# A new planned order of work, and keys projected apart from queries and values, in a four-layer transformer kernel

## The chip, the cores and the metric

The kernel runs on the eight cores of one Trainium2 chip. Every core runs the same program on its own data, and the cores don't talk to one another. A core has TensorE (PE, matrix multiplication), VectorE (DVE), ScalarE (ACT), GpSimd (POOL) and SyncE (SP, which here issues all transfers). The metric is device time in microseconds (us) of the slowest core. Three runs of the kernel before took 488.80, 489.29 and 489.64 us; the median is 489.29.

## The reference

The input is two sequences of 512 tokens with 144 channels, and a condition vector for each. Four transformer layers follow one another. All have 16 heads of 9 channels and an MLP of 576 hidden channels, and each takes shift, scale and gate vectors from the condition. Cut to what matters:

```
mod = silu(c) @ W_ada + b_ada                 # six vectors a layer
h   = norm(x) * (1 + scale) + shift
q, k, v = split(h @ W_qkv + b_qkv)
q, k = norm each head                         # layers 1 (RMS) and 3 (mean, variance, gains)
o   = softmax(q k^T / 3) v ;  x = x + gate * (o @ W_proj + b)
h   = norm(x) * (1 + scale) + shift
x   = x + gate * MLP(h)                       # layer 2: four experts, the top two weighted
```

Heads attend over all 512 tokens of a sequence. The norm of layer 1 is an RMS norm, the others subtract the mean.

## The kernel before

Each core holds one sequence as four tiles of 128 tokens, rolled so that its own tile is tile 0, and computes all of layers 0 to 2. In layer 3 it needs queries for tile 0 alone, but keys and values for all four tiles, so tile 3 must have passed layer 2 before layer 3's attention can be completed.

The steps of a tile in a layer are these. `var` and `xn` normalise; `xT` turns the tile over PE, and ACT applies shift and scale, into `hT`. `qkv` and `qkv_tail` (lines 979 and 982) project: two matmuls in float32, over 128 channels and over the 16 that are left and the bias, of 432 columns (queries, keys, values; 288 where there are no queries) into the PSUM bank WIDE. ACT then copies from it (lines 1115 to 1123). In layers 1 and 3 `head_var` sums the squares of each head on VectorE (line 1359), and POOL raises them to the power -1/2 (line 1461), first for keys, then for queries (`head_rstd_q`); `heads_k` and `heads_q` multiply (lines 1369 to 1373). `split_k` (VectorE) and `split_q` (POOL) write keys and queries as three bfloat16 parts each (lines 1382 to 1393, 1469 to 1474). `turn_k` or `rows_k` turns the keys on PE (line 1005); `spread_d` and `spread_a`, or a DMA, put them into `k_rows`. `rows_q` does the same for queries.

Attention is computed twice over: `max` steps (PE line 866, VectorE line 1218) make scores and take the maximum of each row; `max_split` and `max_rows` write the maxima as two rows of the queries by DMA, so that the second product of scores (`exp`, PE line 886) has them subtracted already and ACT can take the exponential straight from PSUM (line 1045). `pv` (line 903) weighs the values. Tiles 0 and 1 (tile 0 in layer 3) do this in an early part over the first keys and a late part over the rest; the early outcome is kept in `o_early` (line 1251), scaled (`scale_early`, line 1243) and added to the late one. Then come `proj`, a norm, and the MLP: `fc1` into WIDE (lines 828 and 829), `inner`, tanh and `outer` (lines 1335 and 1102) for the GELU, `fc2_a` and `fc2` (line 966) into the bank DVEB. In layer 2 this is done for each of four experts e, and VectorE accumulates each fc2 with its weight into `acc` (lines 1345 and 1347), which frees DVEB.

PSUM has eight banks. MAXB are two for maxima and turned keys, KEYB two for `exp`, `rows_q` and `spread_a`, WIDE one for `qkv` and `fc1`, DVEB one for what VectorE reads, ACTB one for what ACT reads.

The order of instructions on each engine is not written by hand. `dependencies()` lists the parts of all steps, each on one engine, and what each waits for. `plan()` gives each part a rank, which is the longest way from it to the end by the planned durations `PARTS`, adds a head start by kind (`HEAD_START`), and then walks through planned time: whenever an engine is free it takes, of the parts whose inputs are there and whose bank is spare, the most urgent one:

```
rank[p] = length[p] + max([rank[n] + gap(p, n) for n in before[p]], default=0)
...
return rank[part] + HEAD_START.get(part[0][0], 0.0)
...
if best is None or urgent(part) > urgent(best):
    best = part
```

Each engine then executes its list strictly in that order, with semaphores. In the list of dependencies only the last expert of a tile leads on:

```
last_fc2 = put(("fc2", *s), (("fc2_a", *s), "PE"))
return put(("add", l, t), last_fc2, last(("gate", l, 1)))
```

Where the plan expects PE to idle, `turn_on` (line 810) puts dummy matmuls, one per 0.45 us of the planned idle time, up to eight. SP's list has the transfers of rows and maxima, and loads of later weights behind them.

## Time and profile before

| | |
|---|---|
| median of three runs | 489.29 us |
| the profiled execution | 487.94 us, of which the slowest core's span is 486.2 us |
| spans of the eight cores | 478.1 to 486.2 us |
| PE busy (weight loads, beside it) | 419.0 us, 86% (296.4 us, 61%) |
| VectorE busy | 316.0 us, 65% |
| ACT busy | 252.1 us, 52% |
| POOL busy | 82.1 us, 17% |
| mean granted PE clock of the slowest core | 0.931 |

The profile is one execution, on the slowest core. A matmul in float32 shows as two records. Busy shares are means over stretches with different limits: the dummy matmuls (36.5 us of PE's busy time) count as busy, and a matmul's end is modelled. What limits a stretch is read from the order of time and from what each engine waited for there.

### The profile page before, as it was taken

Reading aid. Unit: us, or ns where it says so; the run is one execution under the profiler, and the core shown is the slowest. Engines: PE = TensorE matmul, PEld = TensorE weight load, DVE = VectorE, ACT = ScalarE, POOL = GpSimd, SP = SyncE. Lnnn points to the kernel's source line nnn. Section 1 sums busy time; section 2 is a strip of 40 time slices with the busy share of each in tenths; the row PEclk is TensorE's granted clock in tenths of the full one; section 3 lists DMA queues with packets and bytes.
Section 4 is the critical chain, followed back from the end, with each engine's and each line's share of the span. In section 5 each row is a group of like instructions: output and inputs, shape, how many; then the busy total and the mean of one; then the engine's idle time right before and its main releaser. Section 6 shows DMA issues by size and latency. Waiting matters only on the chain.

```text
span 486.2 us, 11344 instructions; the slowest of 8 cores (478.1 to 486.2 us)
## 1 busy us (share of the span) xinstructions
PE 419.0 (86%) x4323; PEld 296.4 (61%) x4323; DVE 316.0 (65%) x854; ACT 252.1 (52%) x583; POOL 82.1 (17%) x102
## 2 busy tenths in 40 slices
PE   6769999999968699889987988969999997878665
PEld 3337656876746466567754744658787874736333
DVE  7684887675367668787548657885767554683531
ACT  6423767456734554557842744535667752425232
POOL 2343000005535520000101000000003600200200
PEclk8975999798998988999999997989999999997999
DMA  6122140600120600000030101000000110000000
GB/s 155 54 57 70 29 138 2 226 2 5 30 85 2 184 15 17 2 2 2 8 94 15 30 21 38 2 2 1 2 2 2 29 57 2 28 0 3 0 2 6
DMA packets 11787, 17.29 MB, mean 36 GB/s; under 512 B 2060, under 2 KB 10553, under 8 KB 11586
## 3 DMA queue, kind: packets, MB, share of 16 engines
q1 hardware_dynamic: 11735, 16.58, 11.7%
q8 instruction: 35, 0.57, 0.5%
q14 instruction: 17, 0.14, 0.1%
HBM read 8.64 MB, written 0.07 MB: 18 GB/s over the span
## 4 chain that ended last, share of the span: by engine, by line
PE 63%; DVE 16%; ACT 9%; issue 6%; DMA 2%; SPq 2%; POOL 1%; ACTq 0%; DVEq 0%; POOLq 0%
PE ps L903 10%; PE ps L886 8%; PE ps L828 8%; PE ps L866 8%; PE ps L829 8%; PE ps L966 6%; DVE mx L1218 6%; PE ps L810 3%; DVE hid L1335 3%; ACT probs L1045 3%; PE ps L979 2%; PE ps L982 2%; PE ps L913 1%; DMA k_rows<-k_flat 1%; DMA q_rows<-mx_moving 1%
## 5 line engine op out<-in xcount | busy, mean ns | idle before, releaser
L1218 DVE TENSOR_REDUCE mx<-ps 128x2 f32<-128x512 f32 (+3 forms) x212 | 137.2, 676 | 29.6 <-PE ps L866 27.6
L1045 ACT ACTIVATE probs<-ps 128x512 f32<-128x512 f32 x208 | 115.0, 590 | 56.0 <-PE ps L886 53.1
L866 PE MATMUL ps<-k_rows,q_rows 128*128 128x256 bf16 (+4 forms) x320 | 79.8, 329 | 11.5 <-DVE mx L1218 6.9
L886 PE MATMUL ps<-q_rows,k_rows 128*128 128x128 bf16 x832 | 76.3, 230 | 7.9 <-DMA q_rows<-mx_moving 3.7
L886 PEld LDWEIGHTS ps<-q_rows,k_rows 128*128 128x128 bf16 x832 | 58.5, 103 | 30.2 <-ACT probs L1045 11.2
L1456 POOL TENSOR_TENSOR rstd<-mv,half 128x1 f32<-128x1 f32 x29 | 16.0, 550 | 287.9 <-DVE mv L1282 235.4
L903 PE MATMUL ps<-probs,v_unit 128*32 128x128 f32 x1664 | 63.3, 283 | 1.3 <-ACT probs L1045 1.0
L1335 DVE SCALAR_TENSOR_TENSOR hid<-hid,hid_x 128x640 f32<-128x640 f32 x50 | 40.8, 821 | 22.4 <-ACT hid L1097 17.0
L810 PE MATMUL ps<-identb 128*128 128x512 bf16 x112 | 36.5, 415 | 19.1 <-DVE mx L1218 6.2
L828 PE MATMUL ps<-hT,main 128*128 128x128 f32 x250 | 50.5, 284 | 1.2 <-ACT hid L1097 0.5
L903 PEld LDWEIGHTS ps<-probs,v_unit 128*32 128x32 f32 x1664 | 42.1, 112 | 14.8 <-issue 7.0
L866 PEld LDWEIGHTS ps<-k_rows,q_rows 128*128 128x128 bf16 (+1 forms) x320 | 26.5, 103 | 37.7 <-DVE mx L1218 22.8
L829 PE MATMUL ps<-hT_tail,tail 128*128 128x128 f32 x250 | 48.8, 277 | 0.0
L1461 POOL TENSOR_TENSOR hrstd<-hvar,half 128x16 f32<-128x16 f32 x13 | 38.1, 2932 | 55.8 <-DVE hvar L1361 55.4
L966 PE MATMUL ps<-main,hid 128*128 128x144 f32 x250 | 41.2, 315 | 4.3 <-DVE hid L1335 3.8
L828 PEld LDWEIGHTS ps<-hT,main 128*128 128x128 f32 x250 | 38.9, 194 | 6.6 <-ACT hT_tail L1069 2.9
L966 PEld LDWEIGHTS ps<-main,hid 128*128 128x128 f32 x250 | 36.3, 210 | 9.2 <-DVE hid L1335 7.2
L829 PEld LDWEIGHTS ps<-hT_tail,tail 128*128 128x128 f32 x250 | 38.5, 194 | 0.0
L1096 ACT ACTIVATE hid_x<-ps 128x512 f32<-128x512 f32 x25 | 14.9, 596 | 31.8 <-PE ps L829 31.8
L1067 ACT ACTIVATE hT<-ps,mod 128x128 f32<-128x128 f32 x29 | 13.3, 459 | 31.5 <-PE ps L825 30.7
L810 PEld LDWEIGHTS ps<-identb 128*128 128x128 bf16 x112 | 9.8, 100 | 31.4 <-DVE mx L1218 7.9
L1102 ACT ACTIVATE hid<-hid 128x640 f32<-128x640 f32 x25 | 18.4, 735 | 16.2 <-DVE hid L1335 16.1
(173 smaller groups left out, 521.7 us busy)
## 6 DMA issues: line engine op xcount, KB each, us to landing
q_rows<-q_flat SPq DMA_DIRECT2D x39, 108.0 KB
k_rows<-k_flat SPq DMA_DIRECT2D x30, 108.0 KB
main<-in_main SPq DMA_DIRECT2D x1, 2666.0 KB, 9.3
main<-in_main SPq DMA_DIRECT2D x3, 720.0 KB, 6.2
ada<-in_ada SPq DMA_DIRECT2D x3, 432.0 KB
main<-in_main SPq DMA_DIRECT2D x4, 216.0 KB
q_rows<-mx_moving SPq DMA_DIRECT2D x40, 4.0 KB
ada<-in_ada SPq DMA_DIRECT2D x1, 288.0 KB
```

Of the source, the lines that this page charges most:

```text
L810: pe.matmul(ps[:, bank], identb[:], identb[:].unsqueeze(1).broadcast_to([P, NT, P]), start=True, stop=True)
L828: pe.matmul(o, lhs, rhs, start=True, stop=False)
L829: return pe.matmul(o, lhs_tail, rhs_tail, start=False, stop=True)
L866: last = pe.matmul(bank[:, i * width:(i + 1) * width], q_rows[0:rows, t, first_head + i], k_rows[l % 2][0:rows, kts[0]:kts[-1] + 1, first_ ...
L886: last = pe.matmul(bank[:, i * P:(i + 1) * P], k_rows[l % 2][:, kt, g * G + i], q_rows[:, t, g * G + i], start=True, stop=True)
L903: last = pe.matmul(ps[OC * i:OC * (i + 1), OUTB, g * P:(g + 1) * P], v_unit[l % 2][:, kt, g * G + i, :], probs[:, slot, i, :], start=(kt = ...
L966: last = pe.matmul(ps[:, DVEB, 0:C], hid[:, hidden_buffer(l, t, e), c, :], w["w2"][:, e, c, :], start=(c == 0), stop=(c == FC - 1))
L1045: act.activation(flat(probs[:, n % RING]), ps[:, KEYB + bank % 2], ACT.Exp).then_inc(key_read, 1)
L1102: act.activation(m, m, ACT.Tanh, scale=2 * GELU_SCALE).then_inc(hid_tanh, 1)
L1218: dve.tensor_reduce(mx[:, t, part, first_head:first_head + count], scores, AX.X, ALU.max).then_inc(max_read, 1)
L1335: dve.scalar_tensor_tensor(out=m, in0=m, scalar=1.0, in1=flat(hid_x[:, b]), op0=ALU.add, op1=ALU.mult).then_inc(hid_inner if kind == "inne ...
L1461: signal(pool.tensor_tensor(hrstd[:, heads], hvar[:, heads], half[:].broadcast_to([P, H]), ALU.pow), k_rstd if kind == "head_var" else q_r ...
```

## The change

It has three parts.

The plan. The planned durations and head starts are new. A part that frees a full bank now takes on the urgency of the most urgent PE part that waits for that bank (`asked`). Passing on PE between bfloat16 and float32 steps costs 0.09 in the plan (`SWITCH`). From the second expert on, `fc2_a` depends on the accumulation of the expert before.

The projection. `qkv` projects the keys alone (144 columns) into a KEYB bank, where it stands in one line with the exponentials; ACT copies (and in layers 1 and 3 squares) them from there. `qkv_tail` projects queries and values (288 columns, or 144 values) into WIDE. In layers 0 and 2 ACT now copies keys and scaled queries in float32 too, so `split_k` and `split_q` read SBUF, and POOL, not VectorE, subtracts the queries' first part. WIDE is freed by ACT's last copy.

The variances. Keys and queries have a reduce and an add each, with semaphores of their own. In layer 3 the keys' gain is multiplied into the queries' gain once, and `heads_k` loses its second product.

```diff
-    "qkv": (("PE", 0.75),), "qkv_tail": (("PE", 0.75), ("ACT", 0.9)),
-    "qkv_side": (("PE", 0.75),), "qkv_side_tail": (("PE", 0.75), ("ACT", 0.9)),
-    "head_var": (("DVE", 0.75), ("POOL", 2.95)), "head_rstd_q": (("POOL", 2.95),),
...
+    "qkv": (("PE", 0.6), ("ACT", 0.45)), "qkv_tail": (("PE", 0.95), ("ACT", 0.6)),
+    "qkv_side": (("PE", 0.6), ("ACT", 0.45)), "qkv_side_tail": (("PE", 0.95), ("ACT", 0.6)),
+    "head_var": (("DVE", 0.55), ("POOL", 2.95)), "head_rstd_q": (("DVE", 0.55), ("POOL", 2.95)),
...
-    "max": (("PE", 0.23), ("DVE", 0.66)), "max_early": (("PE", 0.18), ("DVE", 0.52)),
+    "max": (("PE", 0.23), ("DVE", 0.66)), "max_early": (("PE", 0.23), ("DVE", 0.65)),
...
+LANDS = {"load": 12.0, "max_rows": 1.3, "rows_q": 2.2, "rows_k": 2.2}
...
-    "rows_q": -15, "spread_d": 3, "spread_a": 3, "turn_k": 3, "split_q": -7, "heads_q": -15, "mods": -22, "gate": 36, "turn_early": -1,
-    "max_rows": 14, "fc1_last": 1, "fc1_a": 25, "fc1_b": 1, "inner": 1, "outer": 1, "fc2_a": 7, "fc2": 1, "add":
-    1, "xn": -2, "var": -6, "head_rstd_q": -10, "exp": -11, "pv": -17, "pv_early": -17, "pv_late": -17, "oT": 5, "proj": -9, "out_copy": -15,
-    "turn_late": -9, "max_split": 6, "qkv": -6, "qkv_tail": -6, "xT": 3, "split_k": 3,
...
+    "rows_q": -7, "spread_d": 3, "spread_a": -11, "turn_k": 3, "split_q": -15, "heads_q": -30, "mods": -12, "gate": 39,
+    "turn_early": -12, "max_rows": 16, "fc1_last": 9, "fc1_a": 29, "fc1_b": 10, "outer": 7, "fc2_a": 4, "add": 3,
+    "var": 8, "head_rstd_q": -18, "exp": -9, "pv": -33, "pv_early": -15, "pv_late": -17, "oT": 15, "proj": -11,
+    "out_copy": -31, "turn_late": -17, "max_split": 20, "qkv": 0, "qkv_tail": 10, "max_late": 18, "share": 16,
+    "route": -1, "qkv_side_tail": 6, "xn": 1, "heads_k": 1, "scale_early": -4, "xT": 15, "head_var": 14, "rows_k": -3,
+    "qkv_side": -1, "turn_out": -4,
 }
 HOP = 0.1
+SWITCH = 0.09
+HALVES = ("max", "max_early", "max_late", "max_rows", "exp", "rows_q", "rows_k", "turn_k", "spread_d", "spread_a")
...
-    "WIDE": (1, {"qkv": None, "fc1_a": None}),
+    "WIDE": (1, {"qkv_tail": "ACT", "fc1_a": None}),
     "MAXB": (2, {"max": "DVE", "max_early": "DVE", "max_late": "DVE", "rows_k": "DVE", "turn_k": "DVE", "spread_d": "DVE"}),
-    "KEYB": (2, {"exp": "ACT", "rows_q": "ACT", "spread_a": "ACT"}),
+    "KEYB": (2, {"exp": "ACT", "rows_q": "ACT", "spread_a": "ACT", "qkv": "ACT", "qkv_side": "ACT"}),
...
-        q = k = put(tail, (qkv, "PE"))
+        k = last(qkv)
+        also((qkv, "PE"), following("projections", (tail, "PE")))
+        also((qkv, "ACT"), following("copied keys", (qkv, "ACT")))
+        q = put(tail, (qkv, "PE"))
+        also((tail, "ACT"), (qkv, "ACT"), following("copied values", (tail, "ACT")))
...
+            if e:
+                also((("fc2_a", *s), "PE"), (("fc2", l, t, e - 1), "DVE"))
...
+    frees = {name: [] for name in HELD}
+    for name, (_, kinds) in HELD.items():
+        frees[name] += [(kind, e) for kind, e in kinds.items() if e]
+    for kind, name in FREES.items():
+        frees[name].append((kind, PARTS[kind][-1][0]))
+
+    def asked(part):
+
+        banks = [name for name in HELD if not spare[name] and (part[0][0], part[1]) in frees[name]]
+        held_up = [urgent(p) for p in waiting["PE"] if holder.get(p[0][0]) in banks]
+        return max([urgent(part)] + held_up)
...
-                if best is None or urgent(part) > urgent(best):
+                if best is None or asked(part) > asked(best):
...
+            took = length[best]
+            if e == "PE":
+                took += SWITCH * ((kind in HALVES) != halves)
+                halves = kind in HALVES
...
-                    if kind == "qkv":
+                    bank = turned_bank(KEY_BANKS, KEYB, key_read, *step)
+                    pe.wait_ge(act_read, use(ACT_BANK, "xT", *step[1:], 0) + 1)
+                    keys = slice(C, 2 * C)
+                    two(bank[:, 0:C], hT[:, 0], hT_tail[:, 0], w["qkv"][:, keys],
+                        w["qkv_tail"][:, keys]).then_inc(key_psum, 1)
+                if kind in ("qkv_tail", "qkv_side_tail"):
+                    if kind == "qkv_tail":
                         take(WIDE_BANK, wide_read, *step)
                         turn_on(step, WIDE)
-                    pe.wait_ge(act_read, use(ACT_BANK, "xT", *step[1:], 0) + 1)
-                    pe.matmul(projection_bank(*step[1:])[:, columns_of(*step[1:])], hT[:, 0],
-                              w["qkv"][:, columns_of(*step[1:])], start=True, stop=False)
-                if kind in ("qkv_tail", "qkv_side_tail"):
-                    pe.matmul(projection_bank(*step[1:])[:, columns_of(*step[1:])], hT_tail[:, 0],
-                              w["qkv_tail"][:, columns_of(*step[1:])], start=False, stop=True).then_inc(qkv_psum, 1)
+                    two(others(projection_bank(*step[1:]), *step[1:]), hT[:, 0], hT_tail[:, 0],
+                        others(w["qkv"], *step[1:]), others(w["qkv_tail"], *step[1:])).then_inc(qkv_psum, 1)
...
+                if kind in ("qkv", "qkv_side"):
+                    t = step[2]
+                    qk, parts, _ = projected(l, t)
+                    n = use(KEY_BANKS, *step)
+                    keys = ps[:, KEYB + n % 2, 0:C].rearrange("p (h d) -> p h d", d=HD)
+                    act.wait_ge(key_psum, n + 1)
+                    if l in NORMED:
+                        if no("head_var", l, t):
+                            act.wait_ge(head_var_ready, no("head_var", l, t))
+                        act.activation(sq[:, H:], keys, ACT.Square).then_inc(k_squared, 1)
+                    else:
+                        act.activation(key_part(parts, 0), packed(keys), ACT.Copy)
+                    act.activation(qk[:, H:], keys, ACT.Copy).then_inc(key_read, 1)
                 if kind in ("qkv_tail", "qkv_side_tail"):
                     t = step[2]
                     qk, parts, _ = projected(l, t)
                     bank = projection_bank(l, t)
-                    read, count = projection_read(l, t)
+                    read, _ = projection_read(l, t)
                     act.wait_ge(qkv_psum, projections.index((l, t)) + 1)
-                    q_and_k = bank[:, 0:2 * C].rearrange("p (h d) -> p h d", d=HD)
+                    queries = bank[:, 0:C].rearrange("p (h d) -> p h d", d=HD)
                     values = bank[:, 2 * C:3 * C].rearrange("p (h d) -> p h d", d=HD)
-                    if l in NORMED:
-                        f = 0 if with_queries(l, t) else H
-                        if no("head_var", l, t):
-                            act.wait_ge(head_var_ready, no("head_var", l, t))
-                        act.activation(sq[:, f:], q_and_k[:, f:], ACT.Square).then_inc(qk_squared, 1)
-                        act.activation(qk[:, f:], q_and_k[:, f:], ACT.Copy)
-                        act.activation(v_unit[l % 2][:, t, :, 0:HD], values, ACT.Copy).then_inc(read, 1)
-                    else:
-                        act.activation(key_part(parts, 0), packed(q_and_k[:, H:]), ACT.Copy)
-                        act.activation(query_part(parts, 0), packed(q_and_k[:, 0:H]), ACT.Copy, scale=HD ** -0.5)
-                        if no(*step) == 0:
-                            act.wait_ge(units_made, 1)
-                        act.activation(v_unit[l % 2][:, t, :, 0:HD], values, ACT.Copy).then_inc(qk_copied, 1)
+                    if l in NORMED and with_queries(l, t):
+                        if no("head_rstd_q", l, t):
+                            act.wait_ge(q_var_ready, no("head_rstd_q", l, t))
+                        act.activation(sq[:, 0:H], queries, ACT.Square).then_inc(q_squared, 1)
+                        act.activation(qk[:, 0:H], queries, ACT.Copy)
+                    if l not in NORMED:
+                        act.activation(query_part(parts, 0), packed(queries), ACT.Copy, scale=HD ** -0.5)
+                        act.activation(qk[:, 0:H], queries, ACT.Copy, scale=HD ** -0.5)
+                    if (l, t) == projections[0]:
+                        act.wait_ge(units_made, 1)
+                    act.activation(v_unit[l % 2][:, t, :, 0:HD], values, ACT.Copy).then_inc(read, 1)
...
+                link(dve.tensor_tensor(head_gain[:, 0], head_gain[:, 0], head_gain[:, 1], ALU.mult))
...
-                if kind == "head_var":
-                    f = 0 if with_queries(l, step[2]) else H
-                    dve.wait_ge(qk_squared, no(*step) + 1)
-                    link(dve.tensor_reduce(hvar[:, f:], sq[:, f:], AX.X, ALU.add))
+                if kind in ("head_var", "head_rstd_q"):
+                    squared, ready, heads = ((k_squared, head_var_ready, slice(H, 2 * H)) if kind == "head_var" else
+                                             (q_squared, q_var_ready, slice(0, H)))
+                    dve.wait_ge(squared, no(*step) + 1)
+                    link(dve.tensor_reduce(hvar[:, heads], sq[:, heads], AX.X, ALU.add))
                     floor, eps = (ALU.max, TINY) if l == RMS else (ALU.add, HD * LN_EPS)
-                    dve.tensor_scalar(hvar[:, f:], hvar[:, f:], eps, None, floor).then_inc(head_var_ready, 1)
+                    dve.tensor_scalar(hvar[:, heads], hvar[:, heads], eps, None, floor).then_inc(ready, 1)
...
-                        link(dve.tensor_tensor(m, m, scale, ALU.mult))
-                        normed = dve.tensor_tensor(m, m, head_gain[:, i:i + 1].broadcast_to([P, H, HD]), ALU.mult)
-                    if kind == "heads_k":
+                        normed = dve.tensor_tensor(m, m, scale, ALU.mult)
+                        if not i:
+                            link(normed)
+                            normed = dve.tensor_tensor(m, m, head_gain[:, 0:1].broadcast_to([P, H, HD]), ALU.mult)
...
-                    if l not in NORMED:
-                        dve.scalar_tensor_tensor(out=packed(rest[:, 0:H]), in0=packed(q_and_k[:, 0:H]), scalar=HD ** -0.5,
-                                                 in1=query_part(parts, 0), op0=ALU.mult, op1=ALU.subtract).then_inc(read, 1)
-                        dve.wait_ge(read, count)
+                        dve.wait_ge(*keys_copied(*step[1:]))
+                    link(dve.tensor_tensor(k_rest, keys, key_part(parts, 0), ALU.subtract))
+                    link(dve.tensor_copy(key_part(parts, 1), k_rest))
+                    dve.tensor_tensor(key_part(parts, 2), k_rest, key_part(parts, 1), ALU.subtract).then_inc(k_split, 1)
...
-                        link(pool.tensor_tensor(left, q, query_part(parts, 0), ALU.subtract))
                     else:
                         pool.wait_ge(*projection_read(l, step[2]))
+                    link(pool.tensor_tensor(left, q, query_part(parts, 0), ALU.subtract))
```

## Rows read from the trace of the kernel before

**Rows 1.** The page: the span, and the chain that ended last by engine.
```profile
span 486.2 us, 11344 instructions; the slowest of 8 cores (478.1 to 486.2 us)
...
PE 63%; DVE 16%; ACT 9%; issue 6%; DMA 2%; SPq 2%; POOL 1%; ACTq 0%; DVEq 0%; POOLq 0%
```

**Rows 2.** The stages: busy us of each engine, granted clock, DMA, of four stretches.
```profile
25.00:50.00 25.00, 20.99 (x120) 14.02 (x121) 16.29 (x37) 7.97 (x18) 9.30 (x17) 0.60 0.22 61
...
425.00:440.00 15.00, 11.50 (x63) 6.30 (x61) 12.35 (x26) 4.78 (x11) 0.00 (x0) 0.87 0.00 0
...
440.00:460.00 20.00, 15.62 (x184) 10.62 (x183) 7.69 (x23) 8.67 (x19) 3.45 (x2) 0.93 0.01 2
...
460.00:486.20 26.20, 15.96 (x124) 9.09 (x123) 8.07 (x26) 7.00 (x17) 0.55 (x1) 0.96 0.01 4
```

**Rows 3.** PE in order of time, 424 to 446 us: start us, us, engine, line, operation.
```profile
428.20 1.49 PE L966 MATMUL ps<-main,hid 128*128 128x144 f32 x10
...
440.55 2.59 PE L966 MATMUL ps<-main,hid 128*128 128x144 f32 x10
```

**Rows 4.** DVE in order of time, the same stretch.
```profile
430.56 0.82 DVE L1335 SCALAR_TENSOR_TENSOR hid<-hid,hid_x 128x640 f32<-128x640 f32 x1
...
434.58 4.31 DVE L1218 TENSOR_REDUCE mx<-ps 128x1 f32<-128x384 f32 x8
...
439.21 0.36 DVE L1347 SCALAR_TENSOR_TENSOR acc<-ps,cw,acc 128x144 f32<-128x144 f32 x1
...
443.26 0.37 DVE L1347 SCALAR_TENSOR_TENSOR acc<-ps,cw,acc 128x144 f32<-128x144 f32 x1 [3.69 <-PE ps L966]
```

**Rows 5.** All engines in order of time, 436 to 486 us.
```profile
447.65 0.75 PE L979 MATMUL ps<-main,hT 128*128 128x288 f32 x2 [0.51 <-ACT hT_tail L1069]
...
448.93 0.29 ACT L1115 ACTIVATE sq<-ps 128x144 f32<-128x144 f32 x1 [0.38 <-PE ps L982]
...
449.91 2.91 POOL L1461 TENSOR_TENSOR hrstd<-hvar,half 128x16 f32<-128x16 f32 x1 [4.14 <-DVE hvar L1361]
...
451.70 0.60 ACT L1052 ACTIVATE attn_t<-ps 128x512 f32<-128x512 f32 x1 [0.55 <-PE ps L903]
...
453.26 0.31 DVE L1373 TENSOR_TENSOR qk<-qk,small 128x144 f32<-128x144 f32 x1
...
454.99 0.32 DVE L1251 COPY o_early<-ps 128x160 f32<-128x160 f32 x1
...
455.13 0.43 PE L1005 MATMUL ps<-identb,parts 128*108 128x128 bf16 x4 [1.26 <-DVE parts L1390]
...
462.94 0.32 DVE L1243 TENSOR_TENSOR o_early<-o_early,taken 128x160 f32<-128x160 f32 x1 [0.30 <-ACT taken L1082]
```

**Rows 6.** Groups of instructions by line and shape: busy us, mean ns, idle before.
```profile
L979 PE MATMUL ps<-main,hT 128*128 128x432 f32 x26 | 13.2, 589 | 1.8 <-ACT hT_tail L1069 1.7
...
L979 PE MATMUL ps<-main,hT 128*128 128x288 f32 x6 | 2.1, 424 | 0.5 <-ACT hT_tail L1069 0.5
...
L979 PEld LDWEIGHTS ps<-main,hT 128*128 128x128 f32 x32 | 5.0, 197 | 4.4 <-ACT hT_tail L1069 2.2 <-issue 1.8
...
L1115 ACT ACTIVATE sq<-ps 128x288 f32<-128x288 f32 x5 | 2.0, 405 | 3.5 <-PE ps L982 3.5
...
L1115 ACT ACTIVATE sq<-ps 128x144 f32<-128x144 f32 x3 | 0.8, 281 | 0.5 <-PE ps L982 0.4
...
L1393 DVE SCALAR_TENSOR_TENSOR rest<-ps,parts 128x144 f32<-128x144 f32 x8 | 3.2, 398 | 0.0
...
L1470 POOL TENSOR_TENSOR rest<-qk,parts 128x144 f32<-128x144 f32 x5 | 2.7, 539 | 0.4
...
L1218 DVE TENSOR_REDUCE mx<-ps 128x2 f32<-128x512 f32 x96 | 63.4, 687 | 17.1 <-PE ps L866 15.9
```

**Rows 7.** All engines in order of time, 5 to 50 us: copies of one projection.
```profile
13.58 0.29 ACT L1119 ACTIVATE parts<-ps 128x144 bf16<-128x144 f32 x1 [2.15 <-PE ps L982]
13.77 0.28 ACT L1120 ACTIVATE parts<-ps 128x144 bf16<-128x144 f32 x1
```

More of the change, by code:

```diff
@@ L121, in part_of @@
     return SOON if t < PARTED[l] and kt < EARLY[l] else LATE
-def frees_wide(l, t):
-    return not side(l, t) and ("qkv_tail" if l in NORMED else "split_k")
 def side(l, t):
@@ L276, in chain_pre @@
         if queries:
-            put(("split_q", l, t), q if l in NORMED else last(("split_k", l, t)))
+            put(("split_q", l, t), q)
         keys, rows_q = turned_keys(l, t), ("rows_q", l, t)
@@ L427, in plan @@
                 idle[best[0]] = now - free_at[e]
-            free_at[e] = now + length[best]
-            ending.append((now + length[best], len(order[e]), best))
+            took = length[best]
+            if e == "PE":
+                took += SWITCH * ((kind in HALVES) != halves)
+                halves = kind in HALVES
+            free_at[e] = now + took
+            ending.append((now + took, len(order[e]), best))
         ending.sort()
@@ L441, in plan @@
                 spare[FREES[kind]] += 1
-            if kind in ("qkv_tail", "split_k") and kind == frees_wide(*part[0][1:3]) and e == PARTS[kind][-1][0]:
-                spare["WIDE"] += 1
             for n in before[part]:
@@ L667, in projected, with keys_copied @@
             return qk2[n], parts2[n], rest2[n]
-        plain = [m for m in projections if m[0] not in NORMED]
-        def copies(l, t):
-            return plain.index((l, t)) + 1
+        def keys_copied(l, t):
+            return key_read, use(KEY_BANKS, projection(l, t)[0], l, t) + 1
         def projection_read(l, t):
```

53 lines of the change are left out of this document (24 added, 29 removed).

## The prediction

> **What bounds the kernel now.** I read the chain of waits by engine first: PE holds 63% of what ended last, DVE 16%, ACT 9%, POOL 1% [rows 1]. Then the stages. Two kinds of stretch come out. In the middle PE is mostly occupied and its clock decides; at 25 to 50 us it is busy 20.99 of 25 us, but at a granted clock of 0.60 [rows 2]. From 425 us on PE is busy only 11.50 of 15, 15.62 of 20 and 15.96 of 26.2 us, dummy turns among them [rows 2]: there one serial string of steps runs to the end, and whatever delays a link of it delays the result. So the order at the start of that string is where a change of order can be priced, and I read it instruction by instruction.
>
> The reader is to see this. PE's second half of expert 2 of the last tile of layer 2 starts at 428.20 and takes 1.49, so its result is there at 429.69 [rows 3]. VectorE reads it (the accumulation, line 1347) only at 439.21 [rows 4]: between them stand `outer` of expert 3 (430.56 + 0.82 = 431.38) and the maxima of layer 3, the last eight of which end at 434.58 + 4.31 = 438.89 [rows 4]. Until that accumulation is done the one DVEB bank is taken, and expert 3's fc2, whose input was ready at 431.38, starts at 440.55 [rows 3]: 9.17 us late. Its accumulation at 443.26 [rows 4] starts the string that ends the kernel: sum, norm, projection of the last keys at 447.65, POOL's power at 449.91, the turned keys at 455.13 [rows 5], then scores, layer 3's second part and its MLP.
>
> The reason is in `dependencies()`: only the last fc2 of a tile goes to `add`. The accumulations of experts 0 to 2 have no successor, their rank is their own 0.35, so every maximum goes ahead of them on VectorE, while PE's most urgent step waits for the bank that they hold.
>
> **The change part by part.**
>
> *Inherited urgency, and fc2_a after the accumulation before it.* The added dependency gives accumulation 2 the rank of expert 3's fc2, and `asked` lifts whoever frees a full bank. Of the 9.17 us nothing is then left but an instruction or two. If half clock goes as well, fc2 takes 1.49 rather than 2.59 [rows 3]: 10.3 at most. What is late next: layer 3's early part, which stood ahead of fc2. Its maxima end at 438.89 [rows 4], and its outcome is copied to `o_early` at 454.99, 16.1 us later [rows 5]; `scale_early` wants it, now at 462.94 [rows 5], then at 453.8. With VectorE's links of the string between the maxima (accumulation, two sums, norm, xn: about six of 0.31 to 0.37 [rows 4, 5], 2.0 us) and without fc2's 2.59 in front of its exponentials, `o_early` comes at about 454.4, so 0.6 us late, and it shares two engines with the string (ACT's copy of the output stands at 451.70, amid the string [rows 5]). I take 2.2 us for that and -7.0 for the term; ends 0 (the early part fills the whole place) and -10.3.
>
> *Keys first.* In layer 3 (tile without queries) PE starts at 447.65 and ACT's square at 448.93: 1.28 us [rows 5], for four records of 288 columns. A record of 432 takes 589 ns and one of 288 takes 424 [rows 6], so 144 columns are worth 0.165 as shown, and 0.12 where records overlap as they do here (estimate). Four records less 144 columns: -0.5. The keys' gain is folded into the queries', which takes one link of VectorE (0.31 and some 0.03 of hand-over, at 453.26 [rows 5]) out of the string: -0.34. Together -0.85. POOL's power stays. Into layers 1 and 2 the keys wait for 144 columns instead of 432 (four records, 0.96 to 1.3), for a square of 281 rather than 405 ns [rows 6] or for one copy less, each 0.19 behind the one before [rows 7]: 1.2 us each. PE has other work there, so I count half: -1.2, ends 0 and -2.4.
>
> *What the split adds to PE.* 16 projections go from two matmuls to four: four more records and loads each, with the same columns. A load is 197 ns [rows 6]: none hidden is 16 x 4 x 0.197 = 12.6 us, all hidden is 0. They overlap the records before them, save one where a group starts: 16 x 0.2 = 3.2, of which 63% [rows 1] lie on the chain: +2.0. The Trainium skill (TensorE: Matmul & The Clock Gate, Step-by-step: what each phase is for) says that the engine pulls weight loads ahead of running matmuls; by that the term would be 0 and the sum 2.0 lower.
>
> *ACT.* Eight plain projections get two more copies, 0.19 apart [rows 7]: 3.0 us. Five normed ones with queries get two squares of 281 for one of 405 [rows 6], and the same for the copy: 5 x 2 x 0.157 = 1.6. Of 4.6 us 9% [rows 1] are on the chain: +0.4. Exponentials in the middle are the cover; without it, +4.6.
>
> *VectorE and POOL.* Eight plain split_k lose the query's 0.398 [rows 6]: -3.2; five more reduces and adds at no more than 0.31 each (the like of the one at 453.26 [rows 5]): +3.1; the folded gain in three earlier tiles -1.0. 16% of -1.1: -0.2. POOL does the query's subtraction instead, 0.539 [rows 6] a tile, but no longer waits for split_k; it is on 1% of the chain [rows 1], so 0, and +0.5 a layer boundary if queries are the last to arrive. The wide bank is freed by ACT alone, which only helps fc1.
>
> *The order elsewhere.* All head starts and costs are new; I can't follow each move. One thing can be counted: early maxima were planned at 0.52 and take 0.687 [rows 6]; 48 of the 96 in that row are early ones, 8.0 us that the plan didn't see and PE met as waits. They are now planned at 0.65. On the other side stands one more stretch at half clock: at 25 to 50 us the clock of 0.60 means 20 us at half [rows 2], in which 16.8 us of PE work would have taken 8.4. So from -8.0 to +8.4; I take -4.0, since waits for VectorE are what the corrected costs bear on and the clock can turn either way.
>
> Sum: -7.0 - 0.85 - 1.2 + 2.0 + 0.4 - 0.2 - 4.0 = -10.9. The profiled execution took 487.94 (486.2 of span [rows 1] and 1.7 around it), which gives 477.0; it lies 1.35 below the median of the runs, 489.29, so the median after is forecast at 478.4.
>
> **The rivals.** *More is regained.* The same correction clears the cold stretch at 25 to 50 us too: 8.4 more, 470. For it: PE idles there behind VectorE's maxima, which the new costs price. Against: the planner knows nothing of clocks, loads or tables cleared at the start.
>
> *The keys cost the exponentials their place.* The key projection takes one of two KEYB banks and ACT's turn in that line; two ACT instructions of 281 ns [rows 6] go between two exponentials, 16 times: 9.0 us, 8.6 more than counted, 487.0. It decides wherever exponentials are what PE waits for; ACT's 9% of the chain [rows 1] speaks against it being everywhere.
>
> *Slower: PE goes cold twice more.* The new order packs tile 3's steps first and leaves fillers for later; where PE then waits for VectorE or a DMA, its granted clock falls to 1.2 GHz, as at 25 to 50 us. One stretch costs 8.4 (above), two cost 16.8: 495.2. From two on, every gain above is gone. For it: the stretches at 0.60, 0.87 and 0.93 [rows 2] each lie where PE has gaps. Against: it needs gaps where PE is dense now. The Trainium skill (TensorE: Matmul & The Clock Gate, HAM oscillation — how this bites in real kernels) tells of the same thing, gaps that re-throttle the engine again and again; the trace agrees with its 0.60.
>
> **How the numbers follow.** Forecast (473 to 483.5): 0.46. More regained (about 470): 0.20. Keys in the exponentials' way (484 to 490): 0.16. Cold twice (about 495): 0.18. What a measurement here can tell from no change is some 0.2%, 1.0 us. Faster: 0.46 + 0.20 + half of 0.16 = 0.74; the same: most of the other half, 0.06; slower: 0.18 and 0.02, 0.20. Range 466 to 492: a quarter of the second case (0.05) lies below it, two thirds of the last (0.12) above.
>
> **What would show it.** Right: the accumulation of expert 2 of the last tile within 2 us of its fc2, expert 3's fc2 within 2 us of `outer`; from its accumulation to the end 42 us as now (486.2 - 443.26) less 0.9 plus about 2; `o_early` copied just before `scale_early`. Two ACT instructions between key projection and split. Wrong: that string starts earlier and the end doesn't follow, so that the early part of layer 3 took its place; or it starts no earlier, as layers 0 to 2 have lost what it won; or a mean granted clock below 0.92 on all cores; or PE's idle time before exponentials grows by more than 5 us, which would be the keys' doing.

## The result, and the profile after

The kernel after is faster: its time is 0.9579 [0.9536, 0.9622] of the kernel before, some 20.6 us less. The single runs were 477.54, 468.86, 467.31, 500.73 and 469.79; the first and the fourth fell in a slower state of the chip that says nothing of the change, and such runs are left out of this ratio and of all below. The profiled run took 468.86, with a span of 467.1 against 486.2 [rows 1]. The forecast was 478.4 from a sum of -10.9: the sign held, the size did not.

The page's span, and the chain by engine, of the kernel after:

```profile
span 467.1 us, 11437 instructions; the slowest of 8 cores (457.5 to 467.1 us)
...
PE 406.6 (87%) x4346; PEld 302.3 (65%) x4346; DVE 313.6 (67%) x853; ACT 257.7 (55%) x609; POOL 87.1 (19%) x110
...
PE 57%; DVE 15%; ACT 9%; issue 7%; DMA 4%; POOL 4%; SPq 2%; ACTq 0%; DVEq 0%; POOLq 0%
...
L827 PE MATMUL ps<-identb 128*128 128x512 bf16 x71 | 23.7, 411 | 12.7 <-DVE mx L1250 6.8
```

PE is busy 12.4 us less, and that is dummy turns: 23.7 us in 71 (the last line), where the kernel before had 36.5 in 112. The rest of PE's busy time is as long as it was (382.9 against 382.5), so what went is waiting. DMA and POOL have taken a larger part of the chain, 4% each.

PE and VectorE in order of time at the end of layer 2, after, the place that [rows 3] and [rows 4] show of before:

```profile
415.91 1.46 PE L984 MATMUL ps<-main,hid 128*128 128x144 f32 x10
417.44 0.36 DVE L1379 SCALAR_TENSOR_TENSOR acc<-ps,cw,acc 128x144 f32<-128x144 f32 x1
418.32 0.82 DVE L1367 SCALAR_TENSOR_TENSOR hid<-hid,hid_x 128x640 f32<-128x640 f32 x1
419.27 1.43 PE L984 MATMUL ps<-main,hid 128*128 128x144 f32 x10
420.74 0.37 DVE L1379 SCALAR_TENSOR_TENSOR acc<-ps,cw,acc 128x144 f32<-128x144 f32 x1 [0.65 <-PE ps L984]
```

Expert 2's product ends at 417.37 and is accumulated 0.07 later (before: 9.52 later, 429.69 to 439.21 [rows 3, 4]); expert 3's product starts 0.13 after `outer` ends, and at the faster clock.

To place the rest I use marks that every kernel here has: the store of X (one VectorE instruction for each tile and layer) on the slowest core of the profiled execution. The columns "layer 2's last tile" (from the third X of layer 2 to the last), "string" (from layer 2's last X to the end) and "span" are stretches. The time of a kernel is that of its slowest core, and the cores spread: layer 2's first X falls at 335.9 to 344.0 over the eight cores of the kernel before. So the last column gives the span of the median core, as a mean over the runs behind the ratio.

| kernel | last X, layer 0 | last X, layer 1 | first X, layer 2 | layer 2's last tile | last X, layer 2 | string | span | median core |
|---|---|---|---|---|---|---|---|---|
| before | 157.5 | 275.2 | 344.0 | 38.2 | 444.0 | 42.2 | 486.2 | 483.8 |
| after | 152.2 | 271.9 | 334.9 | 28.8 | 421.5 | 45.6 | 467.1 | 462.6 |
| dependency alone (e1) | 158.6 | 277.9 | 344.1 | 29.7 | 434.8 | 46.0 | 480.8 | 474.7 |
| after without it (e2) | 152.3 | 265.7 | 334.6 | 38.5 | 430.5 | 43.6 | 474.1 | 470.9 |
| projection alone (e3) | 155.2 | 270.6 | 336.2 | 38.0 | 441.5 | 42.2 | 483.7 | 479.0 |
| plan alone (e4) | 148.6 | 267.8 | 335.4 | 31.2 | 424.2 | 57.8 | 482.0 | 477.3 |
| gates planned late (e6) | 151.8 | 271.6 | 334.8 | 28.8 | 421.4 | 45.7 | 467.1 | 461.9 |
| load moved (e9) | 154.7 | 268.5 | 332.7 | 28.8 | 419.3 | 42.6 | 461.9 | 459.2 |
| old head starts (e11) | 149.7 | 265.5 | 330.2 | 30.3 | 417.2 | 50.0 | 467.2 | 461.8 |
| old early costs (e12) | 156.6 | 274.0 | 338.8 | 29.2 | 425.6 | 45.9 | 471.5 | 468.8 |

Of the 19.1 us of span, 9.1 are won before layer 2's first tile is stored, 4.0 in its next two, 9.4 in its last, and 3.4 are given back in the string.

### The profile page after: what moved, and what is told of

Same layout as the page of the kernel before. It is cut to its first block, busy times and chain, and to the rows that moved or that the text cites. A ratio compares the mean times of both kernels' runs of the same rounds, so it can differ in the third digit from the quotient of the medians.

```text
span 467.1 us, 11437 instructions; the slowest of 8 cores (457.5 to 467.1 us)
## 1 busy us (share of the span) xinstructions
PE 406.6 (87%) x4346; PEld 302.3 (65%) x4346; DVE 313.6 (67%) x853; ACT 257.7 (55%) x609; POOL 87.1 (19%) x110
## 4 chain that ended last, share of the span: by engine, by line
PE 57%; DVE 15%; ACT 9%; issue 7%; DMA 4%; POOL 4%; SPq 2%; ACTq 0%; DVEq 0%; POOLq 0%
PE ps L846 9%; PE ps L921 9%; PE ps L847 9%; PE ps L884 9%; PE ps L904 8%; PE ps L984 7%; DVE mx L1250 3%; POOL hrstd L1491 3%; ACT probs L1065 3%; DMA q_rows<-mx_moving 3%; DVE hid L1367 3%; PE ps L827 2%; DMA k_rows<-k_flat 1%; PE ps L842 1%; ACT hT_tail L1089 1%
## 5 line engine op out<-in xcount | busy, mean ns | idle before, releaser
L1065 ACT ACTIVATE probs<-ps 128x512 f32<-128x512 f32 x208 | 114.5, 590 | 42.9 <-PE ps L904 42.0
L984 PE MATMUL ps<-main,hid 128*128 128x144 f32 x250 | 38.8, 301 | 8.4 <-DVE hid L1367 8.2
L1491 POOL TENSOR_TENSOR hrstd<-hvar,half 128x16 f32<-128x16 f32 x13 | 37.7, 2901 | 30.5 <-DVE hvar L1394 29.9
L984 PEld LDWEIGHTS ps<-main,hid 128*128 128x128 f32 x250 | 34.1, 198 | 12.6 <-DVE hid L1367 7.7
L827 PE MATMUL ps<-identb 128*128 128x512 bf16 x71 | 23.7, 411 | 12.7 <-DVE mx L1250 6.8
L846 PE MATMUL ps<-main,hT 128*128 128x144 f32 (+2 forms) x72 | 20.5, 369 | 2.4 <-ACT hT_tail L1089 2.3
```

The costliest lines, as they stand in the source:

```text
L827: pe.matmul(ps[:, bank], identb[:], identb[:].unsqueeze(1).broadcast_to([P, NT, P]), start=True, stop=True)
L846: pe.matmul(o, lhs, rhs, start=True, stop=False)
L984: last = pe.matmul(ps[:, DVEB, 0:C], hid[:, hidden_buffer(l, t, e), c, :], w["w2"][:, e, c, :], start=(c == 0), stop=(c == FC - 1))
L1065: act.activation(flat(probs[:, n % RING]), ps[:, KEYB + bank % 2], ACT.Exp).then_inc(key_read, 1)
L1491: signal(pool.tensor_tensor(hrstd[:, heads], hvar[:, heads], half[:].broadcast_to([P, H]), ALU.pow), k_rstd if kind == "head_var" else q_r ...
```

## The experiments

**The dependency alone (e1)**, in the kernel before:

```diff
             last_fc2 = put(("fc2", *s), (("fc2_a", *s), "PE"))
+            if e:
+                also((("fc2_a", *s), "PE"), (("fc2", l, t, e - 1), "DVE"))
```

> The kernel before with one thing of the change alone: from the second expert on, fc2_a depends on the accumulation of the expert before. Theory 1 (the accumulation of expert 2 of the last tile held the bank for 9 us in front of the final string): 8 to 11 us faster than before, 478 to 481 us, with that accumulation within 2 us of its fc2 and the last tile's layer 2 done some 10 to 12 us earlier. Rival (layer 3's early part then takes that place): the last tile's layer 2 is done earlier, but the end follows by no more than 3 us, 486 to 489.

0.9871 [0.9842, 0.9899], -6.3 us, between the two theories. The accumulation of expert 2 now comes 0.41 behind its product:

```profile
428.87 1.49 PE L968 MATMUL ps<-main,hid 128*128 128x144 f32 x10
430.77 0.36 DVE L1349 SCALAR_TENSOR_TENSOR acc<-ps,cw,acc 128x144 f32<-128x144 f32 x1
```

Layer 2's last tile takes 29.7 instead of 38.2. Of these 8.5 us the string takes 3.8 back on the slowest core, but that core had a granted clock of 0.90 in its string, the kernel before 0.97. On core 0 of e1, at 0.98, the string is 44.4, so at a like clock it takes 2.2 back.

The last tile is not the only place. In layer 2's first tile, too, the kernel before leaves a product of expert 2 lying, from 337.20 to 340.87:

```profile
335.75 1.45 PE L966 MATMUL ps<-main,hid 128*128 128x144 f32 x10
...
340.87 0.36 DVE L1347 SCALAR_TENSOR_TENSOR acc<-ps,cw,acc 128x144 f32<-128x144 f32 x1
```

In e1 this wait is 0.26. In layer 2's second tile it is 3.20 before and 0.03 in e1. From layer 1's last X to layer 2's first, e1's cores need 66.1 to 66.5 us, where those of the kernel before need 68.3 to 68.9, and the second tile is 0.9 shorter. The slowest core hides it, because its layer 1 ended 2.7 later than before; the median core is 9.1 ahead at the end.

**The kernel after without it (e2)**: the two lines are out, and the planner chooses by `urgent` again. No run takes out `asked` by itself.

```diff
-            if e:
-                also((("fc2_a", *s), "PE"), (("fc2", l, t, e - 1), "DVE"))
...
-                if best is None or asked(part) > asked(best):
+                if best is None or urgent(part) > urgent(best):
```

> The changed kernel without that dependency and without inherited urgency; costs, head starts and the projection stay. Theory 1: the 9 us in front of the final string come back, 476 to 480 us (0.975 to 0.98 of before), with 16 maxima between expert 3's first pass and the accumulation of expert 2. Rival (the new costs and head starts alone mend the end): no more than 3 us slower than the changed kernel, 469 to 472.

0.9732 [0.9713, 0.9751], theory 1: some 7 us are lost of the change's 20.6 (7.5 by the two ratios, 6.5 in mean time against the control e8 below). The inversion is back, as PE and VectorE show in this kernel:

```profile
414.80 1.39 PE L982 MATMUL ps<-main,hid 128*128 128x144 f32 x10
426.88 0.36 DVE L1377 SCALAR_TENSOR_TENSOR acc<-ps,cw,acc 128x144 f32<-128x144 f32 x1
428.11 1.49 PE L982 MATMUL ps<-main,hid 128*128 128x144 f32 x10
```

The product of expert 2 ends at 416.19 and waits 10.69 us for its accumulation. All kernels of the table that carry the dependency do the last tile in 28.8 to 31.2 us, the three without it in 38.0 to 38.5. That the bank held by a late accumulation is worth some 9 us of the last tile, and 6 to 7 of the end, is shown from both sides.

**Projection alone, plan alone (e3, e4).** e3 has the code of the kernel after with the durations (but those of the steps that changed in kind) and head starts of before, and without `asked`, the dependency and `SWITCH`; e4 the reverse, the old projection under the new plan.

```diff
 # e3, against the kernel after
-PARTS, HEAD_START, LANDS, SWITCH, asked(), dependency
+those of the kernel before; qkv*, head_var and head_rstd_q stay new
 # e4, against the kernel before
-PARTS, HEAD_START, LANDS
+those of the kernel after, with SWITCH, asked() and the dependency; qkv*, head_var and head_rstd_q stay old
```

> The changed kernel's projection and variances with the plan of before: its costs for all other steps, its head starts, no inherited urgency, no added dependency, no price for passing between halves. Theory 2 (what was won before the last MLP comes from the plan): 0 to 3 us faster than before, 486 to 489. Rival (it comes from keys that arrive earlier in layers 1 and 2): 8 to 11 faster, 478 to 481.

> The projection and variances of before with the changed plan: new costs for all other steps, new head starts, inherited urgency, the added dependency, the price of passing between halves. Theory 2 (the plan): 16 to 20 us faster than before, 469 to 473. Rival (the keys): only the end is mended, 8 to 11 faster, 478 to 481.

e3: 0.9918 [0.9886, 0.9949], -4.0 us. e4: 0.9863 [0.9839, 0.9888], -6.7 us. Neither theory of either expectation gave these times. Together they are half of what the two parts give jointly, and the marks say why. e3 is 7.8 us ahead at layer 2's first tile and loses 5.3 of it again. The loss is in layer 2's second tile, which takes 35.7 us instead of 29.9, and it is the same inversion, here with expert 1, whose product is done at 357.13 and lies for 8.44 us:

```profile
355.74 1.39 PE L980 MATMUL ps<-main,hid 128*128 128x144 f32 x10
...
365.57 0.36 DVE L1375 SCALAR_TENSOR_TENSOR acc<-ps,cw,acc 128x144 f32<-128x144 f32 x1
```

e4 is 19.8 ahead at layer 2's last X, nearly the 22.5 of the kernel after, and loses 15.6 in a string of 57.8 us (55.0 on core 0, whose clock there was 0.95 rather than 0.86). VectorE in e4, in order of time:

```profile
432.18 0.17 DVE L1383 TENSOR_SCALAR hvar<-hvar 128x16 f32<-128x16 f32 x1
433.19 1.02 DVE L1240 TENSOR_REDUCE mx<-ps 128x1 f32<-128x384 f32 x2 [0.84 <-PE ps L888]
...
460.13 0.32 DVE L1273 COPY o_early<-ps 128x160 f32<-128x160 f32 x1 [6.16 <-PE ps L935]
```

Layer 3's first early maximum starts at 433.19, after the variance of the last tile's heads; `o_early` comes at 460.13, where the kernel after has it at 444.11. There the early maxima start at 415.68, ahead of the last product. In e4 tile 2's keys of layer 3 are split only at 425.95 to 427.43, behind the last tile's MLP. My reading is that the head starts bring the last tile forward, and that only with keys projected apart are the earlier tiles' keys there in time for the early part. It rests on this one pair of kernels, and no run tests it.

**The stretch at half clock, and the wait for layer 1's gates (e5, e6, e7).** The kernel after still has a granted clock of 0.50 at 30 to 50 us, as before [rows 2], and PE stands 3.30 us until 44.56. The profile names no releaser; the step that follows reads layer 1's gate weights, the last of which are issued at 41.39, and I take it that PE waits for them:

```profile
40.20 1.06 PE L904 MATMUL ps<-q_rows,k_rows 128*128 128x128 bf16 x8
41.39 0.37 SPq L729 DMA_DIRECT2D ada_tail<-in_ada_tail  x1
44.56 0.82 PE L846 MATMUL ps<-ada,sB 128*128 128x144 f32 x2 [3.30 <-issue]
```

```diff
 # e5: dummy turns by hand
-for _ in range(min(MOST_TURNS, int(idle[step] / TURN_US))):
+for _ in range(max(warm(step), min(MOST_TURNS, int(idle[step] / TURN_US)))):
 # warm: 5 at ("max_early", 0, 0, 0), 1 at every other early maximum of layer 0
 # e6: in INPUTS_AT
+("gate", 1, 0): 45.0, ("gate", 1, 1): 45.0, ("mods", 1, 0): 45.0, ("mods", 1, 1): 45.0
```

> The changed kernel with dummy turns of TensorE put in by hand: five ahead of the first maximum of layer 0 and one ahead of each further early maximum there. Everything else stays. In the changed kernel the granted clock is 0.50 from about 28 to 50 us, and PE is busy 16.24 of 20 us in 30 to 50; with the new plan on the old projection (the plan-only kernel) the same stretch ran at 1.00 and tile 0's result of layer 0 was stored at 86.9 instead of 93.4. Theory C (that stretch is bound by PE at half clock, so full clock gives back what the prediction priced, 8.4): clock 1.0 in 30 to 50, tile 0 stored 5 to 8 us earlier, the end 4 to 8 us earlier: 461 to 465. Theory D (the stretch is bound by VectorE's maxima and by transfers, so PE's clock only moves its idle time): tile 0 less than 2 us earlier and the end 467 to 470. If the granted clock stays at 0.5 in that stretch, the turns were too few and neither is tested.

> The changed kernel with one thing told to its planner: the gate and modulation weights of layer 1 are not there before 45 us. In the changed kernel all engines stand idle from 41.3 to 44.6 while PE, in order, waits for layer 1's gate weights at 44.56 (3.30 us idle before it). Theory C (the wait holds back layer 0's own steps, which are ready): the gap goes, tile 0 of layer 0 is stored 2.5 to 3.5 us earlier, the end 1.5 to 3.5 us earlier: 465 to 467. Theory D (what PE does after the gap waits for something else, or the reordered rest loses as much): end within 1 us of the changed kernel.

> Both of the last two edits in one kernel: dummy turns in layer 0's early part, and the gate weights of layer 1 planned for 45 us. Theory C (both stalls are on the path): the gains add, 6 to 10 us, 459 to 463. Theory D (neither is): 467 to 470. If the clock is the only one of the two that matters, or the wait the only one, it equals that kernel alone within 1.5 us.

> The changed kernel itself once more, beside the three above on the same chip, as their yardstick: 467 to 470, a ratio to the kernel before of 0.954 to 0.962.

Control (e8): 0.9533 [0.9483, 0.9584], median 469.99. e5: 0.9514 [0.9452, 0.9575], 467.84. e6: 0.9450 [0.9404, 0.9496], 465.5. e7: 0.9467 [0.9424, 0.951], 466.24, as e6 alone. The kernel before took 491.8 in the mean beside these four, 489.1 beside e1 to e4, so their ratios are best compared with one another. The stretch from 30 to 50 us (busy us of PE, weight loads, DVE, ACT and POOL, granted clock, DMA share, GB/s) in the kernel after, e5 and e6:

```profile
30.00:50.00 20.00, 16.24 (x87) 11.14 (x88) 8.23 (x19) 4.77 (x11) 5.27 (x14) 0.50 0.19 55
```
```profile
30.00:50.00 20.00, 15.42 (x125) 10.28 (x124) 9.52 (x23) 5.89 (x14) 4.95 (x14) 0.83 0.20 59
```
```profile
30.00:50.00 20.00, 19.28 (x166) 13.38 (x164) 12.64 (x29) 7.80 (x17) 5.29 (x14) 0.62 0.19 55
```

In e5 the clock is mostly back, tile 0 of layer 0 is stored at 91.5 instead of 93.4, and tile 3 at 155.0 instead of 152.2 on the slowest cores, at the same time within 0.1 on the median core: no gain. In e6 the wait is gone and twice as many matmuls fit; tiles 0, 1 and 2 of layer 0 come 6.2, 8.2 and 5.0 us earlier, and tile 3 0.4 (87.2, 103.6, 126.3, 151.8). From layer 1's last tile on its marks are those of the kernel after to 0.3 us, and the span is the same 467.1. So on this core the gain is lost before layer 1's end.

Yet the runs of e6 are 3.7 us lower than the control's in the mean, with intervals that overlap by a hair, and its median time lies in the range of theory C. The profiled run was its longest (468.87; the others took 464.49 to 466.07), and its core 5 stands apart: the median core stores layer 2's last X at 417.0, against 419.7 in the kernel after and 420.4 in the control. The median core's span differs by less, 461.9 against 463.1 over the runs, so most of the 3.7 us lies in the slowest cores, and which core will be slow isn't shown. With the clock as well (e7) the median core takes 460.4, with the clock alone (e5) 463.6. Theory D holds for the clock (e5). For the wait neither is settled. What takes the gain on core 5 stands, as I read its chain, on POOL:

```profile
127.92 8.85 POOL L1493 TENSOR_TENSOR hrstd<-hvar,half 128x16 f32<-128x16 f32 x3
```

Three powers for layer 1's heads run one behind the other, 2.9 us each, with the keys' split of a later tile behind them. No run shortens them.

**The load between two maxima (e9, e10).** At the end of layer 0 SP issues layer 3's weights between two transfers of maxima; the second lands 6.08 us later, and PE waits for it. The third line is of the chain that ended last (start, us, what), the others are in order of time (after):

```profile
154.42 0.35 SPq L738 DMA_DIRECT2D main<-in_main  x1
154.81 0.64 SPq L787 DMA_DIRECT2D q_rows<-mx_moving  x1
...
154.81 6.08 DMA q_rows<-mx_moving
...
161.03 0.58 PE L904 MATMUL ps<-q_rows,k_rows 128*128 128x128 bf16 x4 [3.42 <-DMA q_rows<-mx_moving]
```

```diff
     order, idle = plan()
+    order["SP"].remove(("load", LAST))
+    order["SP"].insert(order["SP"].index(("max_rows", 1, 1, 0, 1)) + 1, ("load", LAST))
```

> The changed kernel with one step of SP's list moved by hand: the loading of layer 3's weights (seven issues, 1.4 MB) is issued five steps later, behind the row sums of tile 1's first part of layer 1; all other lists stay. In the changed kernel it stands between two transfers of row maxima at the boundary of layers 0 and 1, the second of which takes 6.08 us (elsewhere 1.75) and PE waits 3.42 us for it until 161.03; the kernel before and the gate-only kernel have the same wait, until 168.7 and 161.1. Theory C (this transfer is a wall that takes in whatever layer 0 gains): scores resume at 157 to 158 and the end comes 2.5 to 4.5 us earlier, 464 to 466.5. Theory D (what stands behind the wall, POOL's powers for tiles 2 and 3, is late anyway, or the load now disturbs the transfers behind it): end within 1.5 us of 469.

> The same move of the load of layer 3's weights, in the kernel whose planner knows that layer 1's gate weights land at 45 us (the gate-only kernel, 465.5, where layer 0's first three tiles were 5 to 8 us earlier and the fourth only 0.5). Theory C (the load is the wall between layers 0 and 1): the gain of layer 0's tiles comes through in part, 4 to 7 us under the gate-only kernel, 458.5 to 461.5. Theory D (POOL's three powers in a row at 128 to 137 are the wall, and the load only the last of the late ones): no more than 2 us under the gate-only kernel, 463.5 to 466.

e9: 0.9455 [0.9425, 0.9485], median 463.5, the lowest median of this study, though by ratio e6 is as low; its interval lies below that of the kernel after and touches the control's. e9 to e12 ran on another chip than e1 to e8. The maxima now go out at 155.03 and the load at 165.12:

```profile
155.03 0.63 SPq L789 DMA_DIRECT2D q_rows<-mx_moving  x1
...
165.12 0.39 SPq L729 DMA_DIRECT2D ada<-in_ada  x1
```

Although tile 3 of layer 0 happens to be 2.5 later, layer 1's last X is 3.4 earlier, and it stays 2.2 earlier to the last X of layer 2: theory C. The median core agrees, with 459.2 against 462.6 in the kernel after. The string gives 3.0 more, which is clock (below), not the load. e10, the same move in e6: 0.9464 [0.942, 0.9508], 464.6, no better than e9 and hardly than e6. That is the time of theory D, and POOL's powers are untouched. But the median core, 458.4, is 3.5 lower than in e6, so the load was in the way there too, and the slowest core doesn't show it. That POOL's powers are the wall is argued, not shown.

**Constants (e11, e12).** e11 is the kernel after with the old `HEAD_START`; e12 with three old durations.

```diff
 # e12
-"max_early": (("PE", 0.23), ("DVE", 0.65)), "pv_early": (("PE", 0.55),), "pv_late": (("PE", 0.5),)
+"max_early": (("PE", 0.18), ("DVE", 0.52)), "pv_early": (("PE", 0.85),), "pv_late": (("PE", 0.4),)
```

> The changed kernel with the table of head starts of the kernel before; costs, dependency, inherited urgency and projection are the changed ones. In the prediction the order elsewhere was a term of -4.0, put down to corrected costs, and it came out at about -10. Theory E (that gain is the head starts'): the accumulation stays prompt, so the end string keeps its gain, but the rest loses 6 to 10 us: 475 to 480. Theory F (it is the corrected costs' or the keys'): 467 to 472.

> The changed kernel with three costs of its planner put back: early maxima 0.52 instead of 0.65 on VectorE (0.18 instead of 0.23 on PE), the early part's weighted values 0.85 instead of 0.55, the late ones 0.40 instead of 0.50. The prediction put its -4.0 for the order elsewhere down to the early maxima's price. Theory F (so it is): 472 to 477, with tiles of layer 0 and layer 3's early part later. Theory E (the head starts, tuned around these costs or not, decide): within 2 us of 469. Either way the sign of single tiles may turn, since any changed cost reorders all of it; only the end counts.

e11: 0.9543 [0.9508, 0.9577], 467.68, no different from the kernel after: theory F. Its marks are not the same, though: 4.3 us ahead at layer 2's last X, and a string of 50.0 that gives it all back. Some 3 of that is clock: on core 7, at 0.97 rather than 0.87, the string is 46.9, still 4.2 longer than in the kernel after at a like clock. e12: 0.9661 [0.964, 0.9683], 472.99, some 4 us slower, theory F by its size. But its loss is made in one place, layer 0's last tile (4.4 later, where the load of layer 3's weights then goes out at 156.2 and scores resume at 165.12), and not in the maxima that were repriced. So the three prices together are worth about 4 us in this list; which of them counts, and that it is because PE waits less for maxima, is not shown.

## Why the prediction was right, and where it was not

**The inversion** was read rightly in the last tile. The prediction named the accumulation, the bank and the price: 9.17 us in the trace, 8.5 (e1) and 9.7 (e2 against the kernel after) in the experiments. It looked for it nowhere else, and the 3.67 and 3.20 us in layer 2's first two tiles stand in no term. What is late next was named too: `o_early` is copied right before `scale_early`, in the kernel after:

```profile
444.11 0.32 DVE L1283 COPY o_early<-ps 128x160 f32<-128x160 f32 x1 [1.89 <-PE ps L931]
444.54 0.32 DVE L1275 TENSOR_TENSOR o_early<-o_early,taken 128x160 f32<-128x160 f32 x1
```

The 2.2 taken back for this are 2.2 in e1 at a like clock; here the string is 0.5 longer, the keys' share included.

**Keys first in layer 3**: -0.85 was not seen in the end. On a core that keeps its clock (core 7 of the kernel after) the accumulation that starts the string is at 419.56 and the keys are turned at 431.71:

```profile
419.56 0.37 DVE L1379 SCALAR_TENSOR_TENSOR acc<-ps,cw,acc 128x144 f32<-128x144 f32 x1 [0.66 <-PE ps L984]
424.35 0.51 PE L846 MATMUL ps<-main,hT 128*128 128x144 f32 x2
425.15 0.29 ACT L1132 ACTIVATE sq<-ps 128x144 f32<-128x144 f32 x1 [0.36 <-PE ps L847]
426.43 2.91 POOL L1491 TENSOR_TENSOR hrstd<-hvar,half 128x16 f32<-128x16 f32 x1 [4.37 <-DVE hvar L1394]
429.80 0.30 DVE L1408 TENSOR_TENSOR qk<-qk,hrstd 128x144 f32<-128x144 f32 x1
431.71 0.41 PE L1025 MATMUL ps<-identb,parts 128*108 128x128 bf16 x4
```

Projection to square is 0.80 against 1.28 [rows 5], the forecast's half a microsecond, and the second product with the gain is gone. But square to power is 1.28 against 0.98, power's end to the product 0.46 where it was 0.10 (452.82 to 452.92), and the way to the projection 4.79 against 4.39: the early part's maxima now stand between the string's links on VectorE. In sum 12.15 against 11.87. The saving was real and, as I read it, went to the neighbour that the inversion's step had named.

**The string at the end** came out at +3.4 instead of +1.3, and the rest of that is the clock of the slowest core. From 421.8 us to the end, core 5 (the slowest) and core 7 of the kernel after:

```profile
421.80:467.10 45.30, 33.43 (x314) 21.28 (x314) 20.50 (x59) 17.49 (x39) 4.00 (x3) 0.86 0.01 3
```
```profile
421.80:467.10 45.30, 29.61 (x314) 18.28 (x314) 19.42 (x55) 17.50 (x39) 3.71 (x3) 0.96 0.01 3
```

The same 314 matmuls take PE 3.8 us longer at 0.86. From the string's first accumulation to the end core 5 needs 46.4 us, cores 4 and 7 43.4, the kernel before 42.9 (486.2 - 443.26 [rows 4]). So at a like clock (0.98 on cores 4 and 7, 0.97 before) the string is 0.5 longer, which the +1.3 covers, and the half clock of cores 1, 3 and 5 adds 3.

**What the split adds to PE**: +2.0 was too much. PE's busy time without dummy turns is 382.9 against 382.5, while the weight loads beside it are 5.9 longer, and about 9.3 without those of the dummy turns (9.8 before, 6.4 after): nearly nothing of the added loads shows in PE's work. The Trainium skill (TensorE: Matmul & The Clock Gate, Step-by-step: what each phase is for) says that weight loads are pulled ahead of running matmuls, by which the term would be 0; the 0.4 agrees with it.

**The order elsewhere** is the term that was mis-sized. With the keys, loads, ACT, VectorE and POOL in layers 0 to 2 the sum held -3.0 ahead of layer 2's last tile; measured are -13.1 (9.1 and 4.0). The prediction put it down to the early maxima's price, and e12 gives that price and two others together about the forecast's 4.0, though elsewhere than argued. Some 3 are the inversion in layer 2's first and second tile: e1 does the first in 2.3 less than the kernel before and the second in 0.9 less. The rest can't be given to one edit: at layer 2's first tile the projection alone is 7.8 ahead, the plan alone 8.6, both 9.1, and old head starts in the new plan 13.8. These gains don't add. What the runs show in place of my term is that this mark scatters over 14 us between the lists (330.2 to 344.1 on the slowest cores), with up to 8 between the cores of one list, and that the kernel before was at the late end: the median of its cores, at 341.7, is later than that of any other kernel here (324.0 to 338.2). Why it was I can't say. A list of that kind is worth a range, and mine, -8.0 to +8.4, was centred too near zero and did not reach far enough: with the other terms as forecast, -14.1 is left for this one.

**The rivals.** "More is regained" named the right time, 470, for the wrong reason: the cold stretch is still there, and in e5 warming it is worth nothing that can be measured at the end. The price of 8.4 was PE time, and layer 0's end did not follow PE's time. "Keys in the exponentials' way" did not happen: ACT waits 42.9 us before exponentials where it waited 56.0, and PE's own idle time before them is 7.1 against 7.9. "Cold twice more" did not happen as a whole (0.935 on the slowest core against 0.931), but such stretches (0.62 at 421.8 to 430 us on core 5, 0.53 at 455 to 458) are the 3 us of the string on three cores. The two ACT instructions between key projection and split are there (427.53 and 427.71), and ACT's busy time grew by 5.6 us (252.1 to 257.7) where 4.6 were counted.

That the measured 469 lies within 466 to 492 owes something to luck. The low end of this range was there for "more is regained", which did not happen; the order elsewhere, worth more than three times its -4.0, took the time there instead.

## What to carry to other kernels

In an order made by ranks, look for the step without a successor that holds what an urgent step needs; its price can be read from the trace as the wait behind it, and it held here within a microsecond for the tile, less the 2 us that the steps behind it took back. Look for it in every tile: here it stood in more than the one that was read. Price a stretch that is slow (cold, or waiting) only after asking what the next boundary waits for: 8 us won in layer 0 were gone two layers on in the slowest core, behind POOL's powers and a weight load in the transfer queue, as its chain reads. Read the other cores too, since the slowest can hide a gain. For a whole new order, take the spread between lists as the size of the term, because edits that each win 8 us at a mark alone can win 9 together.

## What was not expected of the hardware

A transfer of 4 KB that was issued right behind 1.5 MB of weights on the same queue took 6.08 us instead of about 1.75, and PE waited for it in the kernels before (5.90) and after.

Cores that run the same list fall into and out of the half clock separately. In the kernel after three of eight (1, 3 and 5) had it in the last 45 us (0.85 to 0.86 against 0.95 to 0.96) and ended at 466.2 to 467.1, the other five at 457.5 to 463.0. On cores 5 and 7 PE stands 2.04 us for VectorE's maxima in the same place of the list. Behind that gap core 5 was granted 0.50, core 7 1.00. The fences show PE's line after the gap and the stretch behind it, first of core 5, then of core 7:

```profile
423.06 0.88 PE L827 MATMUL ps<-identb 128*128 128x512 bf16 x3 [2.04 <-DVE mx L1250]
423.80:430.40 6.60, 6.06 (x27) 4.08 (x25) 3.79 (x10) 2.37 (x8) 1.43 (x1) 0.50 0.00 1
```
```profile
421.89 0.82 PE L827 MATMUL ps<-identb 128*128 128x512 bf16 x3 [2.04 <-DVE mx L1250]
422.60:429.20 6.60, 5.15 (x41) 3.13 (x39) 5.03 (x13) 3.87 (x10) 2.77 (x1) 1.00 0.00 1
```

Why one core fell and the other did not is not shown.
